# Attention layer with routed experts: the load queue's order around the last expert blocks, and the last group's normalisation in halves

## The edit

SyncE reads the second list's registers, and issues the weights of block 13, before it waits for the scattered rows. For the last list it reads the experts from a list of their own, which VectorE now makes ahead of the slots, issues the weights of blocks 21 to 24 before it waits for the rows, and uses the experts' registers for all later weights, in place of a shift and a mask of the slot.
The addition of epsilon for the second normalisation moves from GpSimd to VectorE in all groups; in the last group deviations are computed for two halves of the tiles, and GpSimd raises each half to the power of -0.5 by itself. In that group the probability comes ahead of the places, ScalarE takes the exponentials between two pairs of tiles, TensorE counts ahead of the transpose of block 14, and the last list is made in one go.

```diff
@@ block.sync
             sp.wait_ge(listed, 2)
+            second = dict(zip(range(SECOND, FINAL), slots_from(mybir.EngineType.SP, slots, SECOND, FINAL - SECOND)))
+            load_weights(SECOND, expert_of(second[SECOND]))
             sp.wait_ge(rows_out[0], scattered(8))
             sp.wait_ge(rows_out[1], scattered(7))
-            load_blocks(SECOND, FINAL)
+            load_rows(SECOND, second[SECOND])
+            for t in range(SECOND + 1, FINAL):
+                load_rows(t, second[t])
+                load_weights(t, expert_of(second[t]))
             AHEAD = 4
+            sp.wait_ge(experts_listed, 1)
+            last_experts = experts_from(mybir.EngineType.SP)
+            for n in range(AHEAD):
+                load_weights(FINAL + n, last_experts[n])
             sp.wait_ge(listed, 3)
             ahead = slots_from(mybir.EngineType.SP, last_slots, 0, AHEAD)
-            for n in range(2):
-                load_weights(FINAL + n, expert_of(ahead[n]))
             sp.wait_ge(rows_out[1], scattered(9))
             for n in range(AHEAD):
                 load_rows(FINAL + n, ahead[n])
-            for n in range(2, AHEAD):
-                load_weights(FINAL + n, expert_of(ahead[n]))
             late = slots_from(mybir.EngineType.SP, last_slots, AHEAD, BLOCKS - FINAL - AHEAD)
-            for t, s in zip(range(FINAL + AHEAD, BLOCKS), late):
-                load_rows(t, s)
-                load_weights(t, expert_of(s))
+            for n in range(AHEAD, BLOCKS - FINAL):
+                load_rows(FINAL + n, late[n - AHEAD])
+                load_weights(FINAL + n, last_experts[n])
@@ block.gpsimd
             def scale_x1(r):
-                pool.wait_ge(ln2, LN_STEPS * r + LN_STEPS)
-                wait(pool, xn2_ready, T * (r - 1))
-                wait(pool, pick, PICK_STEPS * (r - 1))
-                pool.tensor_scalar(rstd2[:, r % 2, :], pay[:, r % 2, :, C_STD], EPS, None, ALU.add)\
-                    .then_inc(scale2, 1)
-                pool.wait_ge(scale2, 2 * r + 1)
-                pool.tensor_tensor(rstd2[:, r % 2, :], rstd2[:, r % 2, :], minus_half[:, :], ALU.pow)\
-                    .then_inc(scale2, 1)
+                halves = 2 if r == LAST else 1
+                for h in range(halves):
+                    js = slice(h * T // halves, (h + 1) * T // halves)
+                    pool.wait_ge(ln2, LN2_STEPS * r + (h + 1) * (2 * T // halves + 1))
+                    pool.tensor_tensor(rstd2[:, r % 2, js], rstd2[:, r % 2, js], minus_half[:, js], ALU.pow)\
+                        .then_inc(scale2, 1)
@@ block.vector, stats2_of(r)
+                halves = 2 if r == LAST else 1
                 dve.wait_ge(x1_ready, T * r + T)
                 wait(dve, rows_out[r % 2], scattered(r))
-                for j in range(T):
-                    dve.bn_stats(out=stats2[:, j, :], in_=x_all[:, r * T + j, :]).then_inc(ln2, 1)
-                for j in range(T):
-                    dve.wait_ge(ln2, LN_STEPS * r + j + 1)
-                    dve.bn_aggr(out=pay[:, r % 2, j, C_MEAN:C_STD + 1], in_=stats2[:, j, :]).then_inc(ln2, 1)
+                wait(dve, xn2_ready, T * (r - 1))
+                wait(dve, pick, PICK_STEPS * (r - 1))
+                step_of = LN2_STEPS * r
+                for h in range(halves):
+                    js = range(h * T // halves, (h + 1) * T // halves)
+                    for j in js:
+                        dve.bn_stats(out=stats2[:, j, :], in_=x_all[:, r * T + j, :]).then_inc(ln2, 1)
+                    for n, j in enumerate(js):
+                        dve.wait_ge(ln2, step_of + n + 1)
+                        dve.bn_aggr(out=pay[:, r % 2, j, C_MEAN:C_STD + 1], in_=stats2[:, j, :]).then_inc(ln2, 1)
+                    dve.wait_ge(ln2, step_of + 2 * len(js))
+                    dve.tensor_scalar(rstd2[:, r % 2, js.start:js.stop], pay[:, r % 2, js.start:js.stop, C_STD], EPS,
+                                      None, ALU.add).then_inc(ln2, 1)
+                    step_of += 2 * len(js) + 1
@@ block.vector, list_blocks
+                if 0 in parts and final:
+                    after(8)
+                    dve.reduce_sum(expert[:, 0:count], past[:, 0:count, :], axis=AX.X).then_inc(listing, 1)
                 if 1 in parts:
                     after(7)
                     tt(step[:, 0:E - 1], base[:, 1:E], base[:, 0:E - 1], ALU.subtract).then_inc(listing, 1)
+                    if final:
+                        after(9)
+                        dve.tensor_scalar(experts[:, :], expert[:, 0:count], float(E - 1), None, ALU.min)\
+                           .then_inc(experts_listed, 1)
...
-                    if final:
-                        dve.reduce_sum(expert[:, 0:count], past[:, 0:count, :], axis=AX.X).then_inc(listing, 1)
-                        after(13)
-                        dve.tensor_scalar(experts[:, :], expert[:, 0:count], float(E - 1), None, ALU.min)\
-                           .then_inc(experts_listed, 1)
@@ block.vector, after the groups
             choose(LAST)
+            probability(LAST)
             place_rows(LAST)
-            probability(LAST)
             output_of(12)
-            list_blocks(2, (0,))
-            output_of(13)
-            list_blocks(2, (1,))
-            for t in range(14, BLOCKS):
+            list_blocks(2, (0, 1))
+            for t in range(13, BLOCKS):
                 output_of(t)
@@ block.scalar
             transposed(13)
-            norm2(LAST, (0, 1, 2, 3))
+            norm2(LAST, (0, 1))
             exps_of(LAST)
+            norm2(LAST, (2, 3))
             transposed(14)
@@ block.tensor
             down(12)
+            count(LAST)
             transpose_block(14)
-            count(LAST)
             up(13)
```

More of the change, by code:

```diff
@@ L230, in build_layer @@
         LN_STEPS = 2 * T
+        LN2_STEPS = 2 * T + 1
         PICK_STEPS = 7
@@ L242, in rows_by_act, with scaled2 @@
             return 2 * (k + 1) if k < 2 else T * (k + 1) - 4
+        def scaled2(r):
+            return r + 1 + (r == LAST)
         def loaded(t, ring):
@@ L518, in stats2_of @@
             def stats2_of(r):
+                halves = 2 if r == LAST else 1
                 dve.wait_ge(x1_ready, T * r + T)
                 wait(dve, rows_out[r % 2], scattered(r))
-                for j in range(T):
-                    dve.bn_stats(out=stats2[:, j, :], in_=x_all[:, r * T + j, :]).then_inc(ln2, 1)
-                for j in range(T):
-                    dve.wait_ge(ln2, LN_STEPS * r + j + 1)
-                    dve.bn_aggr(out=pay[:, r % 2, j, C_MEAN:C_STD + 1], in_=stats2[:, j, :]).then_inc(ln2, 1)
+                wait(dve, xn2_ready, T * (r - 1))
[12 more added lines that the diff above has]
+                    step_of += 2 * len(js) + 1
             def shift2_of(r):
-                dve.wait_ge(scale2, 2 * r + 2)
+                dve.wait_ge(scale2, scaled2(r))
                 wait(dve, xn2_ready, T * (r - 1))
@@ L614, in list_blocks @@
                     tt(step[:, 0:E - 1], base[:, 1:E], base[:, 0:E - 1], ALU.subtract).then_inc(listing, 1)
-                    after(9)
+                    if final:
+                        after(9)
+                        dve.tensor_scalar(experts[:, :], expert[:, 0:count], float(E - 1), None, ALU.min)\
+                           .then_inc(experts_listed, 1)
+                    after(9 + final)
                     tt(jumps[:, 0:count, :], past[:, 0:count, :], step[:, :].unsqueeze(1).to_broadcast(j_by_e),
                        ALU.mult).then_inc(listing, 1)
-                    after(10)
+                    after(10 + final)
                     dve.reduce_sum(jump[:, 0:count], jumps[:, 0:count, :], axis=AX.X).then_inc(listing, 1)
-                    after(11)
+                    after(11 + final)
                     stt(slot[:, 0:count], iota, base[:, 0:1], jump[:, 0:count], ALU.add, ALU.add).then_inc(listing, 1)
-                    after(12)
+                    after(12 + final)
                     dve.tensor_scalar(last_slots[:, :] if final else slots[:, there], slot[:, 0:count], float(TABLE),
                                       None, ALU.min).then_inc(listed, 1)
-                    if final:
-                        dve.reduce_sum(expert[:, 0:count], past[:, 0:count, :], axis=AX.X).then_inc(listing, 1)
-                        after(13)
-                        dve.tensor_scalar(experts[:, :], expert[:, 0:count], float(E - 1), None, ALU.min)\
-                           .then_inc(experts_listed, 1)
-                    else:
+                    if not final:
                         stt(base[:, :], scan[:, 0, E:2 * E], float(count), scan[:, 3, E:2 * E],
```

## What the kernel has to compute

```python
x = x + attn(layernorm(x))      # one head: softmax(q k^T) * 128**-0.5, then times v
x = x + ffn(layernorm(x))

def ffn(x):                     # every row goes to its best expert only
    scores = softmax(x @ w_router + b_router)
    p, e = max(scores), argmax(scores)
    h = relu(x @ w1[e] + b1[e])
    return (h @ w2[e] + b2[e]) * p
```

## Baseline

| | before |
|---|---|
| median of 3 runs | 234.91 us |
| the profiled execution, its own time | 237.21 us |
| its span in the trace | 235.5 us |
| TensorE busy in matmuls | 214.1 us (91%) |
| VectorE busy | 140.8 us (60%) |
| ScalarE busy | 119.2 us (51%) |
| GpSimd busy | 97.1 us (41%) |
| output scatters (L403) | 39, 38.8 us, 995 ns each |
| SyncE waiting at L331 for row scatters, from 170 us on | 19.2 us |

### One profiled run, no edit

How to read it: one execution, slowest core, us unless ns; L and a number is a source line. 1 busy time by engine, 2 the same in 40 slices (tenths; PEclk the granted TensorE clock), 3 DMA queues, 4 the chain that set the end, 5 groups by cost and what they waited for, 6 DMA issues and landing times. The chain is left out here.

```text
span 235.5 us, 4574 instructions
## 1 busy us (share of the span) xinstructions
PE 214.1 (91%) x1190; PEld 157.2 (67%) x1190; DVE 140.8 (60%) x516; ACT 119.2 (51%) x293; POOL 97.1 (41%) x158
## 2 busy tenths in 40 slices
PE   7999899999999999999999999999998886996920
PEld 7977456766765765775775677677777775876910
DVE  3696453774676567557449648554569793664730
ACT  2425555475565556566553455447546653563610
POOL 3804002206505603512420520753578577764570
PEclk9999999999999999999999999999999998898995
DMA  4999989999999999998100146980014895675500
GB/s 124 277 246 159 292 184 231 216 206 204 206 205 209 215 208 199 187 213 158 55 1 1 46 142 227 303 288 11 24 60 147 288 308 165 192 229 184 166 14 0
DMA packets 56265, 39.97 MB, mean 170 GB/s; under 512 B 6045, under 2 KB 51744, under 8 KB 56240
## 3 DMA queue, kind: packets, MB, share of 16 engines
q1 hardware_dynamic: 53968, 35.41, 67.9%
q0 software_dynamic: 2272, 4.27, 6.1%
HBM read 7.57 MB, written 22.09 MB: 126 GB/s over the span
## 5 line engine op out<-in xcount | busy, mean ns | idle before, releaser
L974 PE MATMUL ps_st<-qT,keysT 128*128 128x512 f32 x192 | 67.7, 466 | 0.0
L984 PE MATMUL ps_mix<-probsT,xn 128*128 128x512 f32 x128 | 64.8, 595 | 0.0
L395 POOL DMA_INDIRECT expert_rows<-pay,position x32 | 32.1, 1002 | 56.1 <-DVE nxt L570 46.4
L774 ACT ACTIVATE probsT<-ps_st 128x512 f32<-128x512 f32 x64 | 38.2, 596 | 30.7 <-PE ps_st L974 28.7
L403 POOL DMA_INDIRECT out<-block_out,block_in x39 | 38.8, 995 | 31.0 <-DVE block_out L650 20.8
L506 DVE TENSOR_REDUCE neg_max<-ps_max 128x1 bf16<-128x1024 f32 x30 | 36.7, 1225 | 16.4 <-PE ps_max L950 15.9
L974 PEld LDWEIGHTS ps_st<-qT,keysT 128*128 128x128 f32 x192 | 34.2, 189 | 17.4 <-issue 11.3
L984 PEld LDWEIGHTS ps_mix<-probsT,xn 128*128 128x128 f32 x128 | 22.4, 189 | 6.5 <-ACT probsT L774 2.2
L808 ACT ACTIVATE hiddenT<-ps_st,block_w 128x128 f32<-128x128 f32 x58 | 18.2, 365 | 8.9 <-PE ps_st L1056 8.5
L950 PE MATMUL ps_max<-keysT,qT 128*128 128x512 f32 x60 | 20.1, 416 | 0.6 <-DVE neg_max L506 0.6
L1056 PE MATMUL ps_st<-block_T,block_w 128*128 128x128 f32 x116 | 20.1, 300 | 0.0
(11 more groups left out here) (137 smaller groups left out, 325.7 us busy)
## 6 DMA issues: line engine op xcount, KB each, us to landing
expert_rows<-pad_rows SPq DMA_DIRECT2D x64, 264.0 KB, 7.9
block_w<-w_sb SPq DMA_DIRECT2D x21, 321.0 KB, 2.7
block_w<-w_sb SPq DMA_DIRECT2D x18, 193.0 KB, 2.2
block_in<-expert_rows SPq DMA_DIRECT2D x39, 66.0 KB, 2.0
w_sb<-in_L_ffn_w SPq DMA_DIRECT2D x1, 1024.0 KB, 11.1
w_sb<-in_L_ffn_w SPq DMA_DIRECT2D x2, 512.0 KB, 11.0
out<-block_out,block_in POOLq DMA_INDIRECT x39, 2.5
x_all<-in_L_attn_x SPq DMA_DIRECT2D x2, 256.0 KB, 3.1
```

Of the source, the lines that this page charges most:

```text
L395: pool.indirect_dma_start(out=table[:, :], out_offset=bass.IndirectOffsetOnAxis(ap=position[:, r % 2, j:j + 1], axis=0), in_=pay[:, r % 2, ...
L774: act.activation(probsT[:, c, :], ps_st[c % 2], ACT.Exp).then_inc(exp_ready, 1)
L974: last = pe.matmul(ps_st[c % 2], keysT[:, kh, at:at + P], qT[:, g % 3, qh, :], start=(i == 0), stop=(i == 2))
L984: pe.matmul(ps_mix[:, :], xn[:, (g // PER_BATCH) * KC + c, :], probsT[:, c, :], start=(c == 0), stop=(c == KC - 1)).then_inc(mixed, 1)
```

## Forecast, written ahead of the run

GpSimd's output scatters of blocks 12 to 38, 1.28 us each, were taken to set the end, starved by SyncE's late loads. Gains of 3.4 + 0.3 = 3.7 us gave 231.2 us, range 229.3 to 233.6 us.

## On the chip

The kernel now needs 1.1% less time.

| | before | after |
|---|---|---|
| median of 6 runs each | 234.92 us | 232.60 us |
| lowest to highest | 233.84 to 236.74 us | 232.09 to 232.86 us |
| the profiled execution, its own time | 237.21 us | 232.77 us |
| its span in the trace | 235.5 us | 230.6 us |

The ratio is 0.9893, with a 95% interval of 0.9849 to 0.9937: about 2.3 us faster by the medians, and 2.5 us by the ratio, which is that of the means. The two traces alone would say 4.9 us of span (235.5 - 230.6), or 4.4 us by their executions' own times. The execution that was traced before lies 2.3 us above the median of its kernel; the one traced after lies 0.2 us above.

A forecast was written before the change was run, and what follows sets the result against it.

The forecast's parts named there:

- block 33 asked for 2.8 us earlier: SyncE's last loads: two weight loads moved (1.6 us) and 0.15 us less for each of 8 blocks ask for block 33 earlier.
- 3.4 us for the filled gaps: GpSimd's output scatters, blocks 12 to 38: earlier, quicker loads recover 3.4 of 4.4 us lost to blocks not ready.
- 0.3 us for the earlier row scatters: Last group: probability ahead of places and counting ahead of a transpose start row scatters 0.2 to 0.5 us earlier, counted 0.3.
- The feared way to the slow side: 18 expert registers and four weight loads hold block 21's rows several microseconds, GpSimd idles, 236.5 us; 0.05 for over 0.5% slower.
- What was rightly left out: Seven earlier groups, bound by TensorE, should not move; earlier loads of blocks 13 to 20 add nothing, GpSimd being saturated.

## Looking back

### Why the time fell, and by less than the sum

**Main cause: SyncE's earlier and quicker loads keep GpSimd's last 27 output scatters (the train, blocks 12 to 38) from waiting.** The new loads alone, with the last group's normalisation as it was, took 232.65 us against 235.22 us for the kernel before; all of the change except the loads took 235.20 us. Back to back, at their bare pace, the scatters start 1.28 us apart. In the traces the 27 of them lose 4.40 us against that before, 1.96 us with all but the loads, 0.28 us with the whole change and 0.08 us with the loads alone.

**What holds of the mechanism.** The forecast was that the end is set by GpSimd's train of scatters at 1.28 us a block, starved by loads at 1.44 us a block that also began late. After the change the loads follow at 1.25 to 1.28 us, block 25 is asked for 2.3 us earlier against the train's start, and the train runs without a gap. The forecast had block 33 asked for 2.8 us earlier; it was 3.6 us against the train's start (16.9 us behind it, not 20.5). The feed gained more than was forecast, and the time less.

**The term that was mis-sized: 3.4 us for the filled gaps.** The forecast counted 3.4 us of the 4.4 us of gaps, and 0.3 us for an earlier start: 3.7 us in all, 231.2 us. It measured 232.60 us, inside the forecast range of 229.3 to 233.6 us and 1.4 us above its middle value. The 4.4 us were read from one traced execution, which took 237.21 us where the kernel's median was 234.92 us. Both numbers stood side by side, and the difference was never taken off. The changed kernel's trace is of an ordinary execution, and in it the gaps are nearly all gone. The gain that the medians show is 2.3 us; the 4.4 us between the two traced executions hold another 2.1 us, the excess of the first over its median (2.3) less that of the second (0.2).

**Where the excess was.** In every one of eight traces (the two kernels and six that have parts of the change undone, two of these without the output scatter of block 14) a row load among blocks 31 to 34 lands late, and VectorE's outputs, which follow it at two blocks' distance, stand still for a moment. The columns give the jump between two block_out starts, and the gap that it left in the train beyond the issue:

| kernel | VectorE, start to start | jump | gap in the train |
|---|---|---|---|
| before | 213.72 to 217.53 | 3.81 | 2.55 |
| all but the loads | 209.08 to 212.35 | 3.27 | 1.50 |
| old loads, one scatter less | 209.79 to 212.46 | 2.67 | 1.40 |
| the change, two weight loads behind the rows again | 210.80 to 213.94 | 3.14 | 1.50 |
| the change, shift and mask again | 207.76 to 210.47 | 2.71 | none |
| the change, one scatter less | 209.05 to 211.65 | 2.60 | none |
| the loads alone | 211.54 to 214.02 | 2.48 | none |
| the change | 209.97 to 211.74 | 1.77 | none |

With the old loads the late block comes on top of a feed that is already behind, and GpSimd stops. With the new ones blocks 25 to 38 are ready 1.7 to 3.1 us before GpSimd's scatter in the changed kernel's trace, of which 0.79 us pass in every case, and its stall, the smallest of the eight, passes unseen; so do stalls of 2.48 to 2.71 us in three of the kernels that keep the new loads or most of them. Where the two weight loads stand behind the rows again, the stall of 3.14 us stops GpSimd too. The changed kernel's six runs span 0.8 us and the old one's 2.9 us, which fits; but the loads alone, with no gap in their trace either, span 1.7 us.

Three things make the 4.40 us of the trace before. VectorE's outputs came too late from block 26 on: the gaps of 0.35 to 0.68 us ahead of blocks 26 to 30, which the view puts down to issue, end 0.79 us behind an output too, and cost 0.94 us. Then came the late rows of block 33. And behind them TensorE's clock fell, which no other trace shows there: TensorE had waited 1.77 us for the rows, and from 215.6 to 218.9 us it was granted 0.50, its level of 1.2 GHz. With all but the loads it had waited 1.93 us at such a place, and the clock stayed at 1.00, the level of 2.4 GHz. The rows are of the windows view (us, busy of PE, PEld, DVE, ACT and POOL, then granted clock, DMA share and GB/s), before:

```profile
215.60:218.90 3.30, 3.30 (x18) 3.30 (x17) 0.90 (x3) 1.67 (x6) 0.45 (x2) 0.50 0.65 208
```

and with all but the loads:

```profile
210.60:213.90 3.30, 3.26 (x28) 3.22 (x28) 1.68 (x6) 2.23 (x8) 1.38 (x2) 1.00 0.65 197
```

From TensorE's start on the late rows to VectorE's output it took 2.41 us before (215.12 to 217.53) and 1.71 us with all but the loads (210.64 to 212.35), and the next output followed after 1.92 us, not 1.06 us, which left another 0.65 us of gap. By these two traces the lower clock made some 1.35 us (0.70 + 0.65) of the 2.44 us between their losses; that is an estimate, since each is one execution. In none of the other seven traces does the granted clock fall between 202 and 221 us. The changed kernel's own stall in VectorE's timeline:

```profile
209.97 0.35 DVE L671 SCALAR_TENSOR_TENSOR block_out<-block_y,block_in,block_res 128x128 f32<-128x128 f32 x1
211.74 0.35 DVE L671 SCALAR_TENSOR_TENSOR block_out<-block_y,block_in,block_res 128x128 f32<-128x128 f32 x1
```

and the load behind it, in its chain of waits (start, us, what):

```profile
206.88 3.02 DMA block_in<-expert_rows
...
209.95 0.33 PE ps_t L1064
```

**The term that came to nothing: 0.3 us for the earlier row scatters.** They do begin 0.28 us earlier after attention's end, but all of the change except the loads measured a ratio of 0.9994 (0.9970 to 1.0019) to the kernel before. With the new loads the rest of the change adds nothing that could be measured either: 232.65 us without it, 232.60 us with it. A train that starts earlier and then waits for the same late block ends when it did. Leaving one of the 27 scatters out of the kernel with the old loads, 1.28 us of GpSimd's time, moved it by nothing that could be measured (235.36 us).

**The parts do not add.** Putting back only the shift and mask (some 0.16 us for each of 14 blocks) gave 233.34 us, and putting back only the two weight loads 232.98 us, where 2.1 and 1.3 to 1.6 us would follow from their lengths. Either part can be left out and most of the gain stays; what each is worth was inside the scatter of the runs, and the two were not put back together.

**The feared way to the slow side did show, but small.** The 18 expert registers and four weights ahead of the rows were to hold block 21 back by several microseconds, and the time at 236.5 us. The last group's row scatters had landed by 191.5 us (the last began at 188.73 us, and the longest took 2.8 us), and block 21's rows were asked for at 192.98 us: a hold of some 1.4 us. They were asked for 0.5 us later than before (192.50 us), while the train came 0.7 us earlier. GpSimd did not idle for it, but the changed kernel has its least slack there. No scatter in these traces starts less than 0.79 us after its output's end. Block 21 is scattered 1.29 us after it (201.62 against 200.33 us) and block 22 0.86 us after it (202.89 against 202.03 us), so 0.50 and 0.07 us are left. In a kernel with the change but without the output scatter of block 14 the train waited 1.53 us for block 21, and the time fell by 0.2 us only (0.75 us by the ratios to the kernel before), where one scatter's 1.0 to 1.3 us had been expected. TensorE's clock has a part in it: in the changed kernel's trace TensorE waited 2.15 us for block 21's rows and was then granted 0.50 from 197.6 to 200.9 us, and the outputs of blocks 21 and 22 came 1.70 us apart. In the trace with the shift and the mask put back it had waited 1.37 us there and was granted 1.00, these outputs came 1.00 us apart, and block 22 was scattered 2.96 us after its output, 2.1 us more; 0.7 us of these are a later train.

**What was rightly left out.** The seven earlier groups did not move: first to last attention copy took 136.69 us before and 136.64 us after. The earlier loads of blocks 13 to 20 were not tried alone; block 20's output was ready at 194.9 us and scattered at 200.34 us, so it had more than 4 us to spare, and with the old loads it was ready at 195.0 us.

### What to carry to other kernels

Before a gap in a trace is priced, set the traced execution's own time beside the median: 2.3 us of excess here went straight into the forecast. Look also for what else was unusual in it: here TensorE's clock had fallen at the place that was priced. Where an engine works off a queue at its bare pace, a quicker supplier is worth the stalls that its slack takes up, not its own time saved, and parts that feed the same slack do not add. Slack counts only beyond the least time from ready to started, 0.79 us here. Starting the queue earlier was worth nothing while a later item was what it waited for.

### What the runs showed of the hardware

The late row load falls together with a transfer on an instruction queue. Between 200 and 219 us each of the eight traces has one transfer on queue q8, and in that microsecond or the next one of SyncE's load issues takes 0.6 to 1.2 us, or waits longer before it, where 0.45 to 0.49 us are usual. The queues in a short stretch around it (queue, kind: packets, MB, share of 16 engines), before, 210.8 to 212.2 us:

```profile
q8 instruction: 1, 0.02, 6.7%
```

and after, 206.8 to 207.5 us:

```profile
q8 instruction: 1, 0.02, 10.6%
```

SyncE's queue before, at that time (rows and weights of block 33):

```profile
211.21 0.40 SPq L309 DMA_DIRECT2D block_in<-expert_rows  x1
212.24 1.24 SPq L314 DMA_DIRECT2D block_w<-w_sb  x1
```

The weights' issue took 1.24 us instead of the usual 0.49, and by the chain of waits the rows landed 3.87 us after their issue, where the median of the last blocks' loads was 1.9 us:

```profile
211.21 3.87 DMA block_in<-expert_rows
```

The Trainium skill, page "Runtime: NRT & Kernel Launch", section "Instruction fetch mechanics", says that each engine's sequencer fetches instructions in 16 KiB blocks over a DMA queue of its own, and that the cost is mostly hidden. The size agrees (the whole profile after has 10 such transfers with 0.16 MB). That such a fetch causes the late load is not shown, nor whose fetch it is: no run moved it.

The scatter's end in the timeline is not its landing. In the trace after, block 12's scatter shows 0.97 us on GpSimd, but the row load of block 24, which needs that buffer written out, was released 4.88 us after the scatter's start:

```profile
190.00 4.88 DMA out<-block_out,block_in
```

The Trainium skill, page "Perfetto Trace Analysis", section "DMA Instruction — SWDGE (GPSIMD)", says that the shown end of such an instruction is the end of making its descriptors, not of moving the data; this trace agrees, with 0.97 against 4.88 us.
